# Causal attention and butterfly feed-forward on 8 cores: head pairs in the two row halves of the array

## The chip, the cores and the metric

One Trainium2 chip, all 8 of its cores. Every core runs the same program on its own 256 query rows, with no traffic between cores. The metric is the device time of the slowest core in microseconds. Cores 0 to 3 are one die, 4 to 7 the other.

## What is computed

One layer over x of shape (1, 2048, 128), float32. Attention with 16 heads of 8 dimensions; every head's query and key has an amplitude (softplus of a projection, divided by its root mean square over the head) and a phase (pi times tanh of another projection):

```python
q_cos, q_sin = q_amp * cos(q_phi), q_amp * sin(q_phi)      # the same for k
scores = (q_cos @ k_cos.T + q_sin @ k_sin.T) / sqrt(8) * exp(score_log_scale)
attn = softmax(where(causal, scores, -inf));  out = (attn @ v) @ Wo.T
x = layernorm(x + out)
h = butterfly(x @ W_exp + b_exp, up_weights)               # 9 stages, hidden width 512
x = layernorm(x + butterfly(gelu(h + up_bias), down_weights) @ W_con + b_con + down_bias)
```

The butterflies are linear, so the kernel folds them into two weight matrices while it runs.

## The kernel before, in words

**Data.** Core r holds the queries r, r+8, r+16 and so on, 256 of them, and all 2048 keys. Queries and keys stand in one row of 2304 columns (`ALL`), cut into 5 units of 512 columns (the last has 256): unit 0 holds the queries and key tiles 0 and 1, units 1 to 3 four key tiles of 128 each, unit 4 the last two.

**Set-up.** For each unit TensorE projects amplitudes and phases, ScalarE and VectorE make softplus, the root mean square (one `Ln` and one `Exp` for each unit, `rms_log` and `rms_exp`, L621 to L642), tanh, sine and cosine, and VectorE multiplies (`turn`, L876) and splits each value in two fp16 parts (`split`, L883). GpSimd makes three units' squares (`square`, L741). The parts are then moved within the on-chip memory by DMA to `kq` (L324 on SP's queue, and four for the queries on GpSimd's, L752): 48 partitions (three products of parts, cosine and sine, 8 dimensions) by 16 heads by 2304 columns. Each of these DMAs writes 8 partitions of `kq`. The buffer `parts` holds two units, so `split` of unit u waits until unit u-2 has been placed (L888).

**Attention.** A query tile of 256 columns against key tile kt needs only the columns from 16 kt on (`EDGE`), so widths fall from 256 to 16. The work is cut in 42 slots. A slot is some heads of one key tile, two PSUM banks of scores. `scores` (L448) issues, for each bank, one matmul for each head (L467, 48 rows deep) and one that adds the causal mask on the diagonal (L470, identity times a bias, 128 rows deep). ScalarE takes the exponential of both banks in one instruction (L656). `values` (L473) multiplies the probabilities with v, with a column of ones for the sums (L494): 9 output columns for each head, four heads in four strips of 32 columns of the array. There are two score buffers (`NSLOT`), so scores of slot n wait for the exponential of slot n-2 (L461). `values` runs three slots behind (`LAG`). The order of TensorE is written out: scores(n), values(n-3), then what `STEPS` (L65) puts behind slot n: the products that fold the butterflies (`up_lo`, `up_mid`, `down_mid`, `down_lo`, L392 and L403, each full 128 by 128 float32 products in a burst), transposes, and the first query tile's way to the layer norm. In slots 0 and 1 six matmuls of zeros each (`keep_warm`, L367) stand in for `values`, and two mean-square products (L361) stand in slots 2 and 4.

Units 1, 2, 3 and 4 are first needed at slots 8, 24, 34 and 40 (`begins`, L111, L449 to L451).

**VectorE's list** (L1005 to L1061) is one order: the conversion of all units, then `value_load` of a flag and a branch over `row_maxima` (not taken by these inputs), then the feed-forward pieces, then the tail.

**Tail.** After the last `values` TensorE leaves its branch (L571) and comes, past the other branch, to L581: matmuls of zeros, transpose, Wo, layer norm, hidden layer, gelu, second product, layer norm, store. Each step waits with an instruction of its own for a semaphore.

Of the kernel before, what the change touches and what calls it, by code (L numbers as in the profile page):

```python
# [19 lines left out]
BF16 = mybir.dt.bfloat16  # L20
F16 = mybir.dt.float16
# [13 lines left out]
EDGE = P // NCORES  # L35
QT = NQ // P
# [12 lines left out]
ROWS = len(PRODUCTS) * 2 * HD  # L49
# [5 lines left out]
CROWS = ROWS + NMAX  # L55
# [4 lines left out]
LAG = 3  # L60
SOFTPLUS_IS_LINEAR = 20.0
V_ORDER = (2, 3, 1, 4, 0)
RMS_AFTER = ((3, 4), (4, 6))

STEPS = ((("up_lo", 0), 15), (("up_lo", 1), 16), (("up_mid", 0), 18), (("up_mid", 1), 19), (("up_turn",), 27), (("down_mid",), 32),  # L65
         (("o_turn", 0), 33), (("down_lo",), 34), (("attn_turn", 0), 35), (("wo", 0), 36), (("x1_turn", 0), 39), (("hidden", 0), 44), (("o_turn", 1), 44))
WARM = 60
WARM_BETWEEN = 6
SAFE_LOG_SCALE = 2.5
BEHIND = -1.0e30  # L70

NORMS = (0, 1, 0, 1)
# [10 lines left out]
class Slot:  # L83

    def __init__(self, n, pieces, used):
        self.n, self.pieces, self.used = n, pieces, used


def make_slots():
    slots = []  # L90
    for kt in range(KT):
        w = NQ - EDGE * kt
        per_bank = min(BANK // w, H // 2)
        h = 0
        while h < H:
            take = min(2 * per_bank, H - h)
            half = take // 2
            pieces = [(h + i, kt, i // half, (i % half) * w, w) for i in range(take)]
            slots.append(Slot(len(slots), pieces, half))
            h += take  # L100
    return slots


def layer(nc, xT, xq, w_in, wo, log_scale, log_scale_rows, lead, max_lead, up_x, down_x, lo_coef, mid_coef, hi_coef,
# [4 lines left out]
    for sl in slots:  # L109
        first_slot.setdefault(sl.pieces[0][1], sl.n)  # L110
    begins = {first_slot[TILES[u][0]]: u for u in range(NU)}  # L111


    misc_order = [("msq", 3), ("msq", 4)]

    misc_order += [s for s, n in STEPS]
    end_order = [("attn_turn", 1), ("wo", 1), ("y", 0), ("x1_turn", 1), ("y", 1)]
    misc_order += end_order
    misc = {s: (i % 2, i // 2) for i, s in enumerate(misc_order)}
    second_half = first_slot[P // EDGE]  # L120


    after = {n: [] for n in range(last + LAG + 1)}
    place_at = {("msq", 3): 2, ("msq", 4): 4}
    place_at.update(STEPS)
    at = 0
    for s in misc_order:
        if s in end_order:
            continue
        at = place_at[s] = max(at, place_at[s])  # L130
        after[at].append(s)

    with ExitStack() as ctx:
# [11 lines left out]
        lead_sb = sb("lead_sb", [P, EDGE])  # L145
        scale_sb = sb("scale_sb", [P, H])
# [5 lines left out]
        in16 = sb("in16", [P, EDGE])  # L152
        over16 = sb("over16", [P, P // EDGE])
        same_head = sb("same_head", [P, HD, H])
        half_pi = sb("half_pi", [P, 1])
        rms_eps = sb("rms_eps", [P, 1])
        edge_bias = sb("edge_bias", [P, EDGE], BF16)
# [6 lines left out]
        phase = sb("phase", [P, ALL])  # L164
        cosf = sb("cosf", [P, ALL])
# [4 lines left out]
        prob = sb("prob", [P, NPROB, 2, BANK])  # L170
# [18 lines left out]
        o_sb = sb("o_sb", [P, 2, BANK])  # L189
# [14 lines left out]
        max_bias = cosf[:, 0:S // 2]  # L204
# [4 lines left out]
        row_fill = prob[0:NMAX, 0, :, :].rearrange("p a b -> p (a b)").bitcast(F16)  # L209
        ident_bf = sb("ident_bf", [P, P], BF16)  # L210
# [8 lines left out]
        scale_loaded, lead_loaded, coef_loaded, ffn_loaded, tail_loaded = (  # L219
# [28 lines left out]
        def split_count(u, part, cs):  # L248

            return 2 * NSPLIT * u + 2 * part + cs + 1  # L250
# [14 lines left out]
        def by_pool(u, part, cs, a, b):  # L265

            return u == 0 and b == NQ
# [850 lines left out]
```

## Time and profile before

| | us |
|---|---|
| three timed runs | 166.34, 164.53, 169.83 (median 166.34) |
| profiled execution, first to last instruction of the slowest core (core 1) | 164.3 |
| the same, all cores | 152.0 (core 6) to 164.3 |
| TensorE busy on core 1 | 139.6 (85%) |
| ScalarE / VectorE / GpSimd busy on core 1 | 63.4 / 58.1 / 43.8 |

The files give the profiled execution by its span alone; its own time as a run is not listed, so the median of the three stands beside it, 2.0 us above the span. The page profiles one execution on its slowest core; the trace holds all eight. Matmuls are pipelined, so durations of single ones overlap, and a busy TensorE is not one at its peak.

### The profile page before, as it was taken

How to read it: one execution, taken by the hardware profiler on the slowest of the kernel's cores; microseconds unless marked ns; L12 is line 12 of the kernel's file. 1: busy time of each engine (PE TensorE's matmuls, PEld its weight loads, DVE VectorE, ACT ScalarE, POOL GpSimd, SP SyncE). 2: the span in 40 equal slices, each digit the busy share in tenths (PEclk: the TensorE clock that was granted, in tenths of full speed). 3: DMA queues.
4: the chain of work that ended last, by engine and by line, in shares of the span. 5: the costliest groups of instructions: out<-in, count | busy, mean ns of one | idle time of the engine just before them, and what ended most of it. 6: DMA issues, size and time to landing. Idle time of an engine off the chain costs nothing.

```text
span 164.3 us, 3214 instructions; the slowest of 8 cores (152.0 to 164.3 us)
## 1 busy us (share of the span) xinstructions
PE 139.6 (85%) x1123; PEld 72.9 (44%) x1123; DVE 58.1 (35%) x128; ACT 63.4 (39%) x92; POOL 43.8 (27%) x120
## 2 busy tenths in 40 slices
PE   5739980993799999999999999999999999826980
PEld 3316370682341222222444433454475767714960
DVE  3075579978600028400020298110012132110351
ACT  2071998550234345444413144523432244250030
POOL 2084588998987820000000000000000001000111
PEclk9986999699655555555555555555555599995696
DMA  3885001685555555555600000000000000000001
GB/s 81 232 214 197 36 0 38 61 74 52 51 57 62 58 59 72 65 65 76 76 18 0 0 0 4 0 4 0 0 0 4 2 4 2 6 10 4 0 5 31
DMA packets 7542, 7.06 MB, mean 43 GB/s; under 512 B 1248, under 2 KB 6512, under 8 KB 7520
## 3 DMA queue, kind: packets, MB, share of 16 engines
q1 hardware_dynamic: 6512, 5.52, 23.6%
q0 software_dynamic: 432, 1.00, 2.4%
q10 hardware_dynamic: 576, 0.27, 0.8%
q8 instruction: 11, 0.18, 0.5%
q14 instruction: 11, 0.09, 0.2%
HBM read 3.12 MB, written 0.13 MB: 20 GB/s over the span
## 4 chain that ended last, share of the span: by engine, by line
PE 71%; DMA 11%; issue 6%; DVE 4%; ACT 2%; POOL 2%; SPq 1%; POOLq 0%; DVEq 0%; ACTq 0%
PE ps_s L467 23%; PE ps_o L494 20%; PE ps_s L470 8%; DMA kq<-parts 5%; DMA xT_sb<-xT 5%; PE ps_o L367 5%; PE ps_m L392 3%; PE ps_m L403 2%; PE ps_m L445 2%; PE ps_m L361 2%; DVE parts L896 1%; PE ps_s L353 1%; POOL kq L752 1%; DVE cosf L874 1%; PE ps_m L418 1%
## 5 line engine op out<-in xcount | busy, mean ns | idle before, releaser
L656 ACT ACTIVATE prob<-ps_s 128x960 f32<-128x960 f32 (+11 forms) x42 | 36.2, 862 | 67.5 <-PE ps_s L470 67.5
L467 PE MATMUL ps_s<-kq 48*128 48x256 f16 (+15 forms) x256 | 42.7, 289 | 3.7 <-DMA kq<-parts 3.7
L494 PE MATMUL ps_o<-prob,v_ext 128*9 128x256 f32 (+15 forms) x512 | 35.1, 384 | 0.6 <-issue 0.6
L826 POOL TENSOR_TENSOR rstd<-lnv,minus_half 128x1 f32<-128x1 f32 x4 | 2.2, 558 | 100.9 <-DVE lnv L956 100.9
L467 PEld LDWEIGHTS ps_s<-kq 48*128 48x128 f16 x256 | 15.2, 107 | 27.2 <-issue 24.8
L367 PE MATMUL ps_o<-zeros 128*128 128x256 bf16 x117 | 18.3, 321 | 6.5 <-issue 4.6
L470 PEld LDWEIGHTS ps_s<-edge_bias,ident_bf 128*128 128x128 bf16 x84 | 8.7, 103 | 21.8 <-issue 20.8
L470 PE MATMUL ps_s<-edge_bias,ident_bf 128*128 128x32 bf16 (+5 forms) x84 | 18.1, 215 | 0.0
L367 PEld LDWEIGHTS ps_o<-zeros 128*128 128x128 bf16 x117 | 13.0, 114 | 9.6 <-issue 6.7
L494 PEld LDWEIGHTS ps_o<-prob,v_ext 128*9 128x9 f32 x512 | 9.2, 95 | 4.6 <-issue 1.9
L1041 DVE COPY up_feat<-ps_m 128x258 f32<-128x258 f32 x4 | 1.7, 426 | 22.1 <-PE ps_m L392 22.1
L353 PE MATMUL ps_s<-xT_sb,w_sb 128*128 128x512 f32 (+1 forms) x12 | 6.1, 623 | 3.8 <-DMA xT_sb<-xT 2.7
L868 DVE SCALAR_TENSOR_TENSOR amp<-soft,amp 128x512 f32<-128x512 f32 (+1 forms) x5 | 3.0, 607 | 17.4 <-ACT soft L638 17.0
L361 PE MATMUL ps_s<-soft,same_head 128*128 128x512 f32 x6 | 4.1, 770 | 4.8 <-POOL soft L743 4.8
L296 POOL TENSOR_TENSOR fly_a<-lo_mat,lo_sb 128x32 f32<-128x32 f32 x16 | 6.7, 437 | 5.2 <-DMA hi_sb<-hi_coef 4.0
L296 POOL TENSOR_TENSOR fly_b<-lo_mat,lo_sb 128x32 f32<-128x32 f32 x16 | 6.6, 432 | 0.0
L709 ACT ACTIVATE hidT<-ps_s,up_bias_sb 128x128 f32<-128x128 f32 x4 | 1.3, 364 | 11.3 <-PE ps_s L591 11.2
L353 PEld LDWEIGHTS ps_s<-xT_sb,w_sb 128*128 128x128 f32 x12 | 2.2, 209 | 6.5 <-issue 6.4
L605 ACT ACTIVATE soft<-soft 128x512 f32<-128x512 f32 (+1 forms) x5 | 2.9, 577 | 4.7 <-DVE soft L850 4.6
L298 POOL TENSOR_TENSOR lo_mat<-fly_a,fly_b 128x64 f32<-128x64 f32 x8 | 4.2, 522 | 1.1
L874 DVE SCALAR_TENSOR_TENSOR cosf<-phase 128x512 f32<-128x512 f32 (+1 forms) x5 | 3.9, 802 | 1.3 <-ACT phase L612 1.1
L618 ACT ACTIVATE cosf<-cosf,half_pi 128x512 f32<-128x512 f32 (+1 forms) x5 | 3.4, 675 | 2.3 <-DVE cosf L874 2.3
(131 smaller groups left out, 159.8 us busy)
## 6 DMA issues: line engine op xcount, KB each, us to landing
kq<-parts SPq DMA_DIRECT2D x20, 128.0 KB
xT_sb<-xT SPq DMA_DIRECT2D x4, 256.0 KB, 5.1
kq<-parts SPq DMA_DIRECT2D x10, 64.0 KB
lo_sb<-lo_coef POOLq DMA_DIRECT2D x1, 512.0 KB, 6.4
up_feat<-up_x SPq DMA_DIRECT2D x1, 258.0 KB, 8.0
w_sb<-w_in ACTq DMA_DIRECT2D x2, 128.0 KB, 6.7
down_feat<-down_x SPq DMA_DIRECT2D x1, 256.0 KB, 6.9
kq<-parts POOLq DMA_DIRECT2D x4, 64.0 KB, 7.0
```

What stands on the lines that cost most here:

```text
L296: ins = eng.tensor_tensor(pairs(t)[:, :, o, :], pairs(y)[:, :, i, :], w[:, :, :, o_step * o + i_step * i], ALU.mult)
L298: total(eng.tensor_tensor(y, ta, tb, ALU.add))
L353: ins = pe.matmul(bank[:, a:a + cols.stop - cols.start], w_sb[:, 2 * kind + is_key, :], xT_sb[:, cols], start=True, stop=True)
L361: return pe.matmul(bank[:, 0:WIDTH[u]], same_head[:, :, :].rearrange("p d h -> p (d h)"), soft[:, UNITS[u]], start=True, stop=True)
L367: pe.matmul(ps_o[:, 1, 0:NQ], zeros[:, 0:P], zeros[:, 0:NQ], start=True, stop=True)
L392: ins = pe.matmul(m[:, i * (D + 1):(i + 1) * (D + 1)], wide[:, 0, 2 * s[1] + i, :], up_feat[:, 2 * s[1] + i, :], start=True, stop=True)
L467: pe.matmul(ps_s[:, 2 * s + b, col:col + w], kq[0:rows, h, NQ + kt * P:NQ + (kt + 1) * P], kq[0:rows, h, EDGE * kt:NQ], start=(i == 0), st ...
L470: ins = pe.matmul(edge, ident_bf[:, :], edge_bias[:, None, :].broadcast_to([P, used, EDGE]), start=False, stop=True)
L494: ins = pe.matmul(ps_o[32 * j:32 * j + VW, blk // 2, c + EDGE * kt:c + NQ], v_ext[:, kt, h, :], prob[:, sl.n % NPROB, b, col:col + w], sta ...
L618: act.activation(cosf[:, c], cosf[:, c], ACT.Sin, scale=-math.pi, bias=half_pi[:, 0:1])
L656: ins = act.activation(prob[:, sl.n % NPROB, :, 0:w], ps_s[:, 2 * s:2 * s + 2, 0:w], ACT.Exp, scale=DOWN)
L874: dve.scalar_tensor_tensor(out=cosf[:, c], in0=phase[:, c], scalar=-1.0, in1=phase[:, c], op0=ALU.mult, op1=ALU.max).then_inc(phase_abs, 1)
```

## The change

Heads are taken in pairs, and the two heads of a pair stand in the two halves of the partitions: `kq` becomes 128 partitions (16 for each of six rows used, and two rows of zeros filled by two DMAs) by 8 pairs. Each score matmul is 64 rows deep; two of them, one for each half, go to the two banks. The mask is one product of 64 rows for each half. A placing DMA now writes 16 partitions, every eighth. `parts` holds all five units.

The set-up is ordered anew: squares on ScalarE and VectorE, the mean squares of four units in four column strips of one bank, one `Ln` and one `Exp` for the four, then a product that spreads the result to all dimensions. Unit 0 alone is converted ahead of attention; units 1 to 4 are converted beside it, in VectorE's list among the feed-forward pieces. The folding products are cut in pieces, one behind each slot, each as four products of 32 output columns in the strips that `values` uses. The order of key tiles changes: the wide tiles 0 to 7, then the pairs of slots of tiles 8 to 11 with the narrow tiles 15 to 12 between. `values` runs two slots behind; the second half's sums have a bank of their own. The tail stands within the branch, and its waits are carried by the instructions. The slots' counts and widths are as before (42).

```diff
-NSLOT = 2 ... LAG = 3
+LAG = 2
+MASK_UP = 60000.0
-STEPS = ((("up_lo", 0), 15), (("up_lo", 1), 16), (("up_mid", 0), 18), (("up_mid", 1), 19), (("up_turn",), 27), (("down_mid",), 32),
+STEPS = ((("up_lo", 0), 5, 0), (("up_lo", 1), 7, 1), (("up_mid", 0), 14, 0), (("up_mid", 1), 16, 1),
+         (("down_mid",), 19, 0), (("down_lo",), 25, 1), (("up_turn",), 29, 0), (("o_turn", 0), 34, 0), (("attn_turn", 0), 37, 0), (("wo", 0), 39, 0))
+END_STEPS = ((("x1_turn", 0), 0), (("hidden", 0), 0), (("y", 0), 1))
+PIECES = {"up_lo": 2, "up_mid": 2, "down_mid": 4, "down_lo": 4, "up_turn": 2, "o_turn": 2}
-WARM = 60
-WARM_BETWEEN = 6
+WARM = 12
...
-        parts = sb("parts", [P, 2, 2, NSPLIT, BANK], F16)
-        kq = sb("kq", [CROWS, H, ALL], F16)
+        parts = sb("parts", [P, NU, NSPLIT, 2, BANK], F16)
+        kq = sb("kq", [P, HP, ALL], F16)
...
+        def row(x):
+            return kq[x:P:XROWS, :, :]
...
# SP
+            for x in range(MAXROW, XROWS):
+                sp.dma_start(row(x)..., zeros[0:P // XROWS, None, :].bitcast(F16).broadcast_to(...)).then_inc(kq_zeroed, 16)
-                            sp.dma_start(kq[r:r + HD, :, a:b], parts[:, u % 2, cs, part, a - UNITS[u].start:b - UNITS[u].start]).then_inc(placed[u], 16)
+                            sp.dma_start(row(2 * n + cs)[:, :, a:b], parts[:, u, part, cs, a - UNITS[u].start:b - UNITS[u].start]).then_inc(placed[u], 16)
...
# TensorE
+            def by_strips(out_, weights, data, start=True, stop=True):
+                for j in range(P // STRIP):
+                    of = slice(STRIP * j, STRIP * (j + 1))
+                    ins = pe.matmul(out_[of, :], weights[:, of], data, start=start, stop=stop)
+                return ins
...
-                for bank in (0, 1):
-                    for i, (h, kt, b, col, w) in enumerate(p for p in sl.pieces if p[2] == bank):
-                        pe.matmul(ps_s[:, 2 * s + b, col:col + w], kq[0:rows, h, NQ + kt * P:NQ + (kt + 1) * P],
-                                  kq[0:rows, h, EDGE * kt:NQ], start=(i == 0), stop=False)
-                    ins = pe.matmul(edge, ident_bf[:, :], edge_bias[:, None, :].broadcast_to([P, used, EDGE]), start=False, stop=True)
+                for i, g, col in sl.pairs():
+                    for j in (0, 1):
+                        of = slice(HALF * j, HALF * (j + 1))
+                        ins = pe.matmul(ps_s[:, 2 * s + j, col:col + w], kq[of, g, NQ + kt * P:NQ + (kt + 1) * P],
+                                        kq[of, g, EDGE * kt:NQ], start=(i == 0), stop=(i == sl.used - 1 and not mask_here))
+                if mask_here:
+                    for j in (0, 1):
+                        ins = pe.matmul(edge, mask_keys[of, :], mask_cols[of, None, :].broadcast_to([HALF, sl.used, EDGE]), start=False, stop=True)
...
+            def early():
+                pe.wait_ge(v_taken, 1)
+                spread(4)
+                make_values(4)
+                keep_warm(WARM, ps_s[:, 0, :])
+                pe.wait_ge(tanh_done, 3)
+                make_values(0)
+                keep_warm(WARM, ps_s[:, 0, :])
+                pe.wait_ge(tanh_done, 4)
+                spread(3)
+                pe.wait_ge(tanh_done, NU)
+                make_values(2)
+            def finish():
+                keep_warm(6, ps_s[:, 3, :])
+                step(("x1_turn", 0), 0)
+                for blk in range(H // GH):
+                    ins = turn_sums(ps_s[:, 0, :], 1, (blk,)).wait_op(sums_added, blk // 2 + 1, "sem-ge")
+                ins.then_inc(end_made, 1)
+                step(("hidden", 0), 0)
...
+                early()
+                keep_warm(2 * WARM, ps_s[:, 0, :])
+                attention(True)
+                finish()
-            keep_warm(5)
-            step(("attn_turn", 1))
-            keep_warm(7)
-            step(("wo", 1))
-            step(("y", 0))
-            keep_warm(14)
-            step(("x1_turn", 1))
-            keep_warm(7)
...
# ScalarE
+            def rms(g):
+                n, w = STRIP * len(GROUPS[g]), WIDTH[GROUPS[g][0]]
+                act.activation(rinv[0:n, g, 0:w], ps_s[0:n, g, 0:w], ACT.Ln, scale=1.0 / HD, bias=rms_eps[0:n, 0:1]).then_inc(msq_log, 1)
+                act.activation(rinv[0:n, g, 0:w], rinv[0:n, g, 0:w], ACT.Exp, scale=-0.5).then_inc(rms_done, 1)
...
# VectorE
+            def units_beside(n):
+                if n == 0:
+                    turn(1)
+                    split_hi(1)
+                    split_lo(1)
+                elif n == 5:
+                    turn(2)
+                elif n == 10:
+                    split_hi(2)
+                    split_lo(2)
...
+            def feed_forward_beside(n):
+                if n == 4:
+                    hi_stage(1, down_feat[:, :, :], 1, down_hi_done)
+                elif n == 7:
+                    take_up("up_lo", 0)
+                elif n == 8:
+                    hi_stage(1, down_feat[:, :, :], 0, down_hi_done)
+                elif n == 9:
+                    take_up("up_lo", 1)
...
+            with dve.If(flag < 1):
+                beside_exps(True)
+                finish()
```

## Rows read from the trace of the kernel before

**Rows 1.** The page: its first line, and TensorE's granted clock in 40 slices.
```profile
span 164.3 us, 3214 instructions; the slowest of 8 cores (152.0 to 164.3 us)
PEclk9986999699655555555555555555555599995696
```
**Rows 2.** The page's part 4: the chain that ended last, by line.
```profile
PE ps_s L467 23%; PE ps_o L494 20%; PE ps_s L470 8%; DMA kq<-parts 5%; DMA xT_sb<-xT 5%; PE ps_o L367 5%; PE ps_m L392 3%; PE ps_m L403 2%; PE ps_m L445 2%; PE ps_m L361 2%; DVE parts L896 1%; PE ps_s L353 1%; POOL kq L752 1%; DVE cosf L874 1%; PE ps_m L418 1%
```
**Rows 3.** The page's part 5: attention's groups, busy us and mean ns of one.
```profile
L656 ACT ACTIVATE prob<-ps_s 128x960 f32<-128x960 f32 (+11 forms) x42 | 36.2, 862 | 67.5 <-PE ps_s L470 67.5
L467 PE MATMUL ps_s<-kq 48*128 48x256 f16 (+15 forms) x256 | 42.7, 289 | 3.7 <-DMA kq<-parts 3.7
L494 PE MATMUL ps_o<-prob,v_ext 128*9 128x256 f32 (+15 forms) x512 | 35.1, 384 | 0.6 <-issue 0.6
```
**Rows 4.** Stretches of core 1; last three columns: granted clock, DMA share, GB/s.
```profile
39.00:42.00 3.00, 0.00 (x0) 0.00 (x0) 2.33 (x5) 0.00 (x0) 2.71 (x7) 1.00 0.53 48
42.00:60.00 18.00, 17.77 (x80) 5.61 (x80) 2.13 (x4) 6.77 (x8) 14.03 (x49) 0.51 0.57 58
```
**Rows 5.** Core 1, chain in order of time: start, us, what; one slot and a burst.
```profile
42.23 0.58 PE ps_s L467 x2
43.62 1.28 PE ps_o L367 x6
...
59.69 0.51 PE ps_s L467 x2
60.34 0.51 PE ps_s L467 x2
61.00 0.97 PE ps_o L494 x8
```
**Rows 6.** Core 6 at the upper clock: TensorE and ScalarE in one slot.
```profile
54.14 0.92 ACT L656 ACTIVATE prob<-ps_s 128x896 f32<-128x896 f32 x1 [0.44 <-PE ps_s L470]
54.45 0.36 PE L467 MATMUL ps_s<-kq 48*128 48x224 f16 x2
55.28 0.59 PE L494 MATMUL ps_o<-prob,v_ext 128*9 128x240 f32 x8
```
**Rows 7.** Stalls in attention: core 6, then two stretches of core 2.
```profile
60.86 0.34 PE L467 MATMUL ps_s<-kq 48*128 48x208 f16 x2 [2.36 <-issue]
77.01 0.43 DVE L1041 COPY up_feat<-ps_m 128x258 f32<-128x258 f32 x1 [10.31 <-issue]
...
59.00:60.00 1.00, 0.34 (x6) 0.12 (x2) 0.00 (x0) 0.70 (x1) 0.84 (x3) 1.00 0.56 53
61.00:62.00 1.00, 1.00 (x9) 0.32 (x5) 0.00 (x0) 0.71 (x1) 0.00 (x0) 0.50 0.56 64
```
**Rows 8.** Core 6: SP's issues to kq, and their landing.
```profile
23.40 48.07 SPq L324 DMA_DIRECT2D kq<-parts  x30
DMA to landing us min/median/max: 4.1/5.3/7.0
```
**Rows 9.** Core 1, how attention comes to start: squares, issues, landing.
```profile
27.54 3.44 POOL L743 TENSOR_TENSOR soft<-amp 128x512 f32<-128x512 f32 x3 [0.20 <-POOL lo_mat L298]
27.81 1.52 DVE L896 TENSOR_TENSOR parts<-phase,parts 128x512 f16<-128x512 f32 x1
32.82 8.95 DMA kq<-parts
```
**Rows 10.** Core 1, the tail: chain in order of time.
```profile
142.77 0.32 PE ps_o L494 x20
...
144.75 4.60 issue
149.35 1.23 PE ps_o L367 x5
...
150.79 1.49 PE ps_o L367 x7
...
161.53 0.34 DVE x L959
```

More of the change, by code:

```diff
@@ L83, with __init__, pairs, heads @@
 class Slot:
-    def __init__(self, n, pieces, used):
-        self.n, self.pieces, self.used = n, pieces, used
+    def __init__(self, n, kt, first, used):
+        self.n, self.kt, self.first, self.used = n, kt, first, used
+        self.w = NQ - EDGE * kt
+        self.span = used * self.w
+    def pairs(self):
+        return [(i, self.first + i, i * self.w) for i in range(self.used)]
+    def heads(self):
+        return [(2 * g + j, j * self.span + col) for i, g, col in self.pairs() for j in (0, 1)]
 def make_slots():
-    slots = []
+    by_tile = []
     for kt in range(KT):
[L92 to L104, printed above, removed]
+        most = min(BANK // (NQ - EDGE * kt), HP)
+        need = -(-HP // most)
+        g = 0
+        of_tile = []
+        for i in range(need):
+            take = -(-(HP - g) // (need - i))
+            of_tile.append((kt, g, take))
+            g += take
+        by_tile.append(of_tile)
+    order = [x for of_tile in by_tile[:P // EDGE] for x in of_tile]
+    several = [x for of_tile in by_tile[P // EDGE:] if len(of_tile) > 1 for x in of_tile]
+    single = [x for of_tile in reversed(by_tile[P // EDGE:]) if len(of_tile) == 1 for x in of_tile]
+    for i, x in enumerate(several):
+        order.append(x)
+        order.extend(single[i:i + 1])
+    return [Slot(n, kt, g, take) for n, (kt, g, take) in enumerate(order)]
+def layer(nc, xT, xq, w_in, wo, log_scale, log_scale_rows, lead, lead_rows, max_lead, up_x, down_x, lo_coef, mid_coef, hi_coef,
           up_bias, out_biases, out):
@@ L669, in _ @@
             act.wait_ge(consts_ready, 1)
-            softplus(0)
-            softplus(1)
+            for u in range(NU):
+                softplus(u)
+                if u in (1, 2):
+                    square(u - 1)
             act.wait_ge(scales_split, 1)
@@ new lines, in units_first, with beside_exps, finish @@
+            def units_first():
+                for u in (1, 2, 3, 4):
+                    turn(u)
+                    split_hi(u)
+                    split_lo(u)
+            def beside_exps(with_units):
+                dve.wait_ge(keep_ready, 1)
+                for sl in slots:
+                    if with_units:
+                        units_beside(sl.n)
+                    else:
+                        mask(sl)
+                    feed_forward_beside(sl.n)
+            def finish():
+                scale(1, x1, x1).then_inc(x1_ready, 1)
+                add_sums()
+                turn_x1(0)
+                attend_second()
+                turn_attn(1)
+                add_bias(0)
+                add_wo(1)
+                second = measure(1, x1)
+                scale(second, x1, x1).then_inc(x1_ready, 1)
+                turn_x1(1)
+                add_bias(1)
+                add_y(0)
+                third = measure(0, x2)
+                scale(third, x2, x2).then_inc(x2_ready, 1)
+                add_y(1)
+                scale(measure(1, x2), x2, x2).then_inc(x2_ready, 1)
@@ L1014, in _ @@
-            softplus(1)
             bound(3)
+            softplus(2)
+            square(2)
             bound(4)
+            softplus(3)
+            square(3)
+            scale_queries()
+            softplus(4)
+            square(4)
+            edges()
             normalise(0)
-            for u in (2, 3, 4):
-                softplus(u)
             absolute_phase(0)
+            values(1)
             absolute_phase(1)
+            turn(0)
+            split_hi(0)
             absolute_phase(2)
-            turn(0)
```

859 lines of the change are left out of this document (455 added, 404 removed).

## The prediction

> **What bounds the kernel now.** The page's first line gives a span of 164.3 us on core 1 [rows 1]. The runs' median, 166.3, lies 2.0 above it; I sum against the span and add 2.0 at the end. Next I read the chain that ended last: the scores (L467) have 23% of the span, the masks (L470) 8%, the products with v (L494) 20% [rows 2], that is 37.8, 13.1 and 32.9 us. ScalarE's 42 exponentials are busy for 36.2 us and wait for scores [rows 3]. So TensorE sets attention's pace on this core. In time, attention starts at 42.2 [rows 5] and its last product with v ends at 143.1 [rows 10]: 42.2 us of set-up, 100.9 of attention, 21.2 of tail.
>
> Then the clock. TensorE idles from 39 to 42, and from 42 on is granted half speed, 1.2 GHz [rows 4], through slice 31 of 40, about 131 us [rows 1]. Within that stretch one slot reads: two pairs of score matmuls with a mask behind each, 59.69 to 61.00, and 0.97 for v, 2.28 us in all [rows 5]. Core 6 begins attention with no such pause, at 2.4 GHz, and a slot lasts some 1.35 us there; its scores' pairs take 0.36 (width 224) where core 1 has 0.51 (width 240) [rows 5, 6]. It falls to the lower level after idling 2.36 us, and core 2 after idling two thirds of one microsecond [rows 7]. On core 6 two waits of another kind hold attention: the DMAs that place the keys, 30 issues over 48 us, 1.6 us each [rows 8], and a VectorE gap of 10.3 us put down to issue, just behind its branch [rows 7]. Core 1 is too slow to meet them. A faster TensorE will.
>
> **The change part by part.**
>
> *Score pairs.* Two heads stand in two row halves. If they run side by side, 256 score matmuls cost as 128: 37.8 to 18.9, and 84 masks as 42: 13.1 to 6.5. Removed: 25.4 us at the present clock. No row shows two row halves together; the nearest shows column strips together: 8 products of 384 ns each [rows 3] within 0.97 us [rows 5], 3.1 us of work. Bounds: nothing saved if they run in turn, 25.4 if side by side; I take 25.4, as L494 is the nearest row. More than half could go where a switch of shape between L467 and L470 costs something now, less than half where narrow slots are bound by issue; I let these cancel.
>
> The page "TensorE: Matmul & The Clock Gate" of the Trainium skill, Part 3, reports 3.07 times for four row tiles, so tiles lose something against the ideal. By that share of 0.77 two would give 1.54 times, and 50.9 would become 33.1 instead of 25.5, 7.6 us more; no row of this trace shows it.
>
> *What leaves attention.* The two mean-square products (L361, 2% or 3.3 us [rows 2]) go to the set-up, and twelve matmuls of zeros (two bursts of 1.28 [rows 5]) go, as `values` starts one slot earlier: 5.8 us together. It can be less, 3.3, if slot 0's exponential is waited for instead.
>
> *Folding products in strips.* They stream the same columns, four strips together, so 5% of the chain (L392, L403 [rows 2]) stays 8 us; at worst, in turn, four times that, 25 more. I take 0 by the L494 row. What is new is that each is one piece a slot, so ScalarE's scores come at an even pace.
>
> *Attention at the lower level:* 100.9 - 25.4 - 5.8 = 69.7. *At the upper level* ScalarE binds. Its 36.2 us [rows 3] with no gap are the floor; with core 6's gap of 0.44 a slot [rows 6] they are 54.7. Two buffers and a wait carried by the instruction put it between: 45.
>
> *Which level.* Attention starts after 24 matmuls of zeros and `early`, so I expect a warm start. Slots 0 to 11 then cost about 1.1 (an exponential of 1.02 or less and a short gap) instead of 2.28/2 + 0.49 = 1.63 (half of the 1.31 us of scores and masks, and 0.97 [rows 5]): 12 x 0.53 = 6.4 us gained. At slot 8 TensorE meets unit 1, which VectorE converts only beside attention, and a pause there is what took core 6 and core 2 down [rows 7]. The slowest of eight cores is the one on which this happens and nothing raises it again. Attention: 69.7 - 6.4 = 63.3.
>
> *Placing.* Core 6's 1.6 us for each DMA is longer than an issue, and the DMA share during it is 0.57 [rows 4]. Writing 16 partitions instead of 8 may raise that share: a unit of six DMAs then takes between 9.6 (nothing changes) and 9.6 x 0.57 = 5.5 us. The page "DMA: Bandwidth & Descriptors" of the Trainium skill (section on why a semaphore counts to 16) says that the outer dimensions of both sides set the number of engines; by it 8 engines become 16 and the lower figure holds. The two zero rows add 1.2 MB on SP's queue, issued in the idle time before the parts; 0, at worst 4 us ahead of the first scores.
>
> *Start.* Now the last query parts leave VectorE at 29.3, GpSimd is held by three squares to 31.0, issues to 32.8, and the landing ends 8.95 later, at 41.8 [rows 9]. The squares go elsewhere and the list for unit 0 is no shorter (one `Ln` and one `Exp` for four units save time, but tanh waits for all units' softplus), so the parts are out at about 29.5, issued by 30.7; with core 6's landings of 4.1 to 7.0 [rows 8] the first scores come at 34.8 to 37.7, with core 1's 8.95 at 39.7. I take 36: 6.2 us gained.
>
> *Tail.* TensorE's 4.60 us put down to issue stand where it leaves its branch and passes the other; then 1.23 of zeros before the transpose, and 1.49 before Wo [rows 10]. The attention rows were ready at 145.5, so 5.0 us go with the first two and about 1.0 with the third. The first tile's x1 transpose and hidden product now stand in the tail, partly beside VectorE's sums: +0.8. Some 20 waits lose their own instruction, 0 to 0.1 each: -0.5. What is dropped in zeros may leave the last products at the lower clock, 0 to +1. VectorE and TensorE now jump over the other branch behind their last work; beside the store that is free, and at most about 4.6 - 2.4 = 2.2 if the end waits for it. 21.2 - 6.0 + 0.8 - 0.5 = 15.5.
>
> *Sum:* 36 + 63.3 + 15.5 = 114.8 of span, and 2.0 around it: 116.8, say **117 us**. Its own range: 106 (the upper level for most slots) to 128 (the lower level throughout, 121.2 + 2.0, and a start at 39.7).
>
> **The rivals.**
>
> *A. The upper level holds on every core.* For it: the array's two halves are both in use now, unit 1 may land in time, and no burst stops ScalarE. Against: a fall after a pause as short as core 2's [rows 7]. Then ScalarE binds: 36 + 45 + 15.5 + 2.0 = 98.5, from 94 to 106.
>
> *B. The halves don't run side by side.* Nothing in the profile excludes it. 36 + (100.9 - 5.8) + 15.5 + 2.0 = 148.6; 138 to 158, as a partly warm start can help.
>
> *C. VectorE's gap comes again.* The 10.3 us on core 6 follow VectorE's `value_load` and branch, at a time when keys are being placed [rows 7]. The new list has that branch in front of all of units 1 to 4. For it: the same place. Against: the body is now taken and not passed over. Unit 1 is then ready 10 us late, slot 8 waits that long and the clock falls: 117 + 10 = 127, 122 to 135.
>
> *D. Halves in turn, and each change of half drained.* TensorE would finish one half's matmul before it starts the other's. Then the 289 ns of one [rows 3] replace the 148 of the chain (37.8/256): 256 x 0.141 = 36 us on B, 185 us, slower than before. It decides from (166.3 - 148.6)/256 = 69 ns for each change on. For it: a matmul's duration really is longer than its spacing. Against: the four strips of L494 are changed at each product and show no such wait. The page "TensorEngine Tiling (Array Packing)" of the Trainium skill, Key Properties, says that changing the tiling mode drains the array; the halves keep one mode, and by that rule only the step from scores to v and back pays.
>
> **Chances.** The forecast 0.50; A 0.26; B 0.11; C 0.09; D 0.04. The range of eight in ten: 97 to 134. It holds the forecast, most of A and nearly all of C, and leaves B and D out. A measurement of this kernel tells about 2% from no change. Faster by more than 2%: 0.50 + 0.26 + 0.11 + 0.09 = 0.96 less 0.01 for a B made worse = 0.95; within 2%: 0.01; slower: 0.04.
>
> **What would show it.** Right: scores of a wide slot at 1.2 GHz take 0.65 us instead of 1.31, or at 2.4 GHz the exponentials follow each other within 0.2 us; first scores between 35 and 38; the last products with v to the store in 15 to 16 us, without the gap of 4.6; DMA share near 1 while keys are placed. Wrong: two halves whose spacing is that of one; a gap of VectorE behind its branch; TensorE idle at slots 8, 24 or 31 for unit 1, 2 or 4 for more than 3 us; a clock at the upper level through all of attention (then A); first scores after 40.

## The result and the profile after

The changed kernel takes 101.7 us (median of five, 100.1 to 102.7), the kernel before beside it 168.3 (164.5 to 169.9): a ratio of 0.606, 95% interval 0.591 to 0.621. The forecast was 117 us in a range of 97 to 134. The time lies nearer to rival A's 98.5, given 0.26, than to the likeliest case. Executions of every kernel fall in two states, and the medians below are over both; in the faster one alone they are 100.3 us for the changed kernel, 101.0 for halves_in_turn, 102.8 for one_half (profiled in the slower one), 99.6 and 99.5 for the two without zeros ahead, 101.7 for each kernel with other pieces and 100.1 for units_first, while half_of_48_rows_no_zeros has no execution in it.

The page: its first line, TensorE's granted clock in 40 slices, the chain by engine, and three groups of attention on core 7, the slowest.

```profile
span 98.8 us, 3134 instructions; the slowest of 8 cores (95.6 to 98.8 us)
PEclk9999999999669999997599999999999999997596
PE 43%; DVE 18%; DMA 12%; issue 10%; SPq 7%; ACT 1%; DVEq 1%; POOL 1%; POOLq 1%
L725 ACT ACTIVATE prob<-ps_s 128x1024 f32<-128x1024 f32 (+10 forms) x42 | 35.2, 862 | 16.8 <-PE ps_s L522 16.0
L516 PE MATMUL ps_s<-kq 64*128 64x256 f16 (+15 forms) x256 | 15.6, 226 | 4.3 <-DMA kq<-parts 2.9
L522 PE MATMUL ps_s<-mask_cols,mask_keys 64*128 64x32 f16 (+3 forms) x84 | 8.1, 186 | 0.0
```

Against [rows 1]: a span of 98.8 for 164.3, and the lower level in two short dips (one ahead of attention, one at slot 8) and in the tail instead of from slice 10 to slice 31. Against [rows 3]: the exponentials take what they took, but wait 16.0 us for scores where they waited 67.5, and the 256 score matmuls are busy for 15.6 us instead of 42.7.

TensorE in time on core 7: a slot at the upper level, the wait at slot 8, a slot at 1.2 GHz, and one after the level came back. Columns: start, us, what, in brackets the idle time before it and what ended it.

```profile
39.09 0.38 PE L516 MATMUL ps_s<-kq 64*128 64x240 f16 x4
39.31 0.18 PE L522 MATMUL ps_s<-mask_cols,mask_keys 64*128 64x32 f16 x2
39.42 0.62 PE L549 MATMUL ps_o<-prob,v_ext 128*9 128x256 f32 x8
...
45.55 0.37 PE L516 MATMUL ps_s<-kq 64*128 64x224 f16 x4 [2.28 <-DMA kq<-parts]
45.74 0.19 PE L522 MATMUL ps_s<-mask_cols,mask_keys 64*128 64x32 f16 x2
45.86 0.95 PE L549 MATMUL ps_o<-prob,v_ext 128*9 128x240 f32 x8
...
47.18 0.56 PE L516 MATMUL ps_s<-kq 64*128 64x224 f16 x4
47.52 0.24 PE L522 MATMUL ps_s<-mask_cols,mask_keys 64*128 64x32 f16 x2
47.69 0.99 PE L549 MATMUL ps_o<-prob,v_ext 128*9 128x240 f32 x8
...
49.72 0.37 PE L516 MATMUL ps_s<-kq 64*128 64x224 f16 x4
```

Four scores and two masks last 0.31 us at the upper level (45.55 to 45.86, width 224) and 0.51 at the lower (47.18 to 47.69). Before, four scores and two masks of width 224 took 0.83 us at the upper level (54.45 to 55.28 [rows 6]) and 1.31 at the lower (59.69 to 61.00 [rows 5], width 240). The dip is seen too: at slot 8 TensorE waits 2.28 us for unit 1, the level falls, and by 49.7 the matmuls are at the upper one again. In stretches (last three columns: granted clock, DMA share, GB/s):

```profile
35.00:50.00 15.00, 11.75 (x180) 5.18 (x178) 12.60 (x16) 10.15 (x11) 10.57 (x17) 0.89 0.20 54
50.00:65.00 15.00, 14.54 (x316) 7.84 (x314) 11.24 (x18) 12.99 (x17) 0.00 (x0) 1.00 0.41 108
65.00:80.00 15.00, 13.16 (x408) 8.56 (x405) 3.60 (x7) 10.69 (x13) 0.00 (x0) 1.00 0.13 30
```

All eight cores do the same in this execution: a wait of 2.3 to 2.8 us at slot 8, a fall, and the upper level again 3.4 us after the fall. From 50 to 65 us TensorE is busy for 14.54 of 15 us and the exponentials for 12.99. The gaps between exponentials are short and end with a mask of TensorE, and TensorE waits for no exponential there. So TensorE still sets the pace, with ScalarE close behind; later, with narrow slots, nothing is full.

```profile
49.23 6.08 ACT L725 ACTIVATE prob<-ps_s 128x896 f32<-128x896 f32 x7 [0.52 <-PE ps_s L522]
55.59 0.81 ACT L725 ACTIVATE prob<-ps_s 128x768 f32<-128x768 f32 x1 [0.28 <-PE ps_s L522]
56.58 2.42 ACT L725 ACTIVATE prob<-ps_s 128x768 f32<-128x768 f32 x3 [0.17 <-PE ps_s L522]
```

The tail on core 7: the last products with v, the transpose, and TensorE's last two groups.

```profile
83.14 0.47 PE L549 MATMUL ps_m<-prob,v_ext 128*9 128x80 f32 x16 [0.17 <-ACT prob L725]
83.54 0.83 PE L422 MATMUL ps_s<-zeros 128*128 128x256 bf16 x6
84.20 0.27 PE L477 MATMUL ps_m<-ident,x 128*128 128x128 f32 x1
84.31 0.60 PE L492 MATMUL ps_s<-ident,o_sb 128*128 128x128 f32 x4
...
90.19 1.97 PE L620 MATMUL ps_s<-x1T,up_w 128*128 128x128 f32 x8 [0.38 <-DVE x1T L1063]
91.95 1.91 PE L622 MATMUL ps_o<-down_feat,hidT 128*128 128x128 f32 x8
```

The 4.60 us put down to issue [rows 10] are gone. By these views core 1 before and core 7 after compare so:

| stage | before | forecast | rival A | after |
|---|---|---|---|---|
| start to first scores | 42.2 | 36 | 36 | 35.15 |
| attention | 100.9 | 63.3 | 45 | 48.5 |
| tail | 21.2 | 15.5 | 15.5 | 15.2 |
| around the span | 2.0 | 2.0 | 2.0 | 2.9 to the median |

Of 65.5 us of span, 7.1 come from the start, 52.4 from attention and 6.0 from the tail.

### The profile page after: what moved, and what is told of

The parts are those of the page before. It is cut to its first block, busy times and chain, and to the rows that moved or that the text cites. A ratio compares the mean times of both kernels' runs of the same rounds, so it can differ in the third digit from the quotient of the medians.

```text
span 98.8 us, 3134 instructions; the slowest of 8 cores (95.6 to 98.8 us)
## 1 busy us (share of the span) xinstructions
PE 81.1 (82%) x1189; PEld 48.5 (49%) x1189; DVE 56.8 (57%) x114; ACT 60.0 (61%) x87; POOL 29.7 (30%) x72
## 4 chain that ended last, share of the span: by engine, by line
PE 43%; DVE 18%; DMA 12%; issue 10%; SPq 7%; ACT 1%; DVEq 1%; POOL 1%; POOLq 1%
DMA xT_sb<-xT 7%; PE ps_s L516 7%; SPq L370 7%; PE ps_o L549 6%; DMA kq<-parts 5%; PE ps_s L422 5%; PE ps_m L549 4%; PE ps_s L399 3%; PE ps_s L416 3%; PE ps_s L433 3%; DVE amp L922 2%; DVE trig L935 2%; PE ps_m L416 2%; PE ps_m L428 2%; PE ps_s L409 2%
## 5 line engine op out<-in xcount | busy, mean ns | idle before, releaser
L725 ACT ACTIVATE prob<-ps_s 128x1024 f32<-128x1024 f32 (+10 forms) x42 | 35.2, 862 | 16.8 <-PE ps_s L522 16.0
L516 PE MATMUL ps_s<-kq 64*128 64x256 f16 (+15 forms) x256 | 15.6, 226 | 4.3 <-DMA kq<-parts 2.9
L549 PE MATMUL ps_o<-prob,v_ext 128*9 128x256 f32 (+7 forms) x256 | 17.8, 349 | 0.0
L516 PEld LDWEIGHTS ps_s<-kq 64*128 64x128 f16 x256 | 6.7, 94 | 15.0 <-issue 14.8
L422 PE MATMUL ps_s<-zeros 128*128 128x256 bf16 x71 | 11.5, 326 | 1.9 <-DVE zeros L1203 1.9
L422 PEld LDWEIGHTS ps_s<-zeros 128*128 128x128 bf16 x71 | 8.2, 117 | 3.9 <-issue 1.8
L522 PE MATMUL ps_s<-mask_cols,mask_keys 64*128 64x32 f16 (+3 forms) x84 | 8.1, 186 | 0.0
L549 PE MATMUL ps_m<-prob,v_ext 128*9 128x128 f32 (+7 forms) x256 | 6.3, 226 | 1.4 <-issue 1.2
L935 DVE TENSOR_TENSOR trig<-trig,amp 128x1024 f32<-128x1024 f32 (+1 forms) x5 | 5.6, 1126 | 1.3 <-DVE amp L922 1.0
L943 DVE TENSOR_TENSOR parts<-trig,parts 128x1024 f16<-128x1024 f32 (+1 forms) x5 | 5.7, 1136 | 0.4
## 6 DMA issues: line engine op xcount, KB each, us to landing
kq<-zeros SPq DMA_DIRECT2D x2, 576.0 KB, 11.5
```

The source lines that it names most:

```text
L422: pe.matmul(bank[:, 0:NQ], zeros[:, 0:P], zeros[:, 0:NQ], start=True, stop=True)
L516: ins = pe.matmul(ps_s[:, 2 * s + j, col:col + w], kq[of, g, NQ + kt * P:NQ + (kt + 1) * P], kq[of, g, EDGE * kt:NQ], start=(i == 0), stop ...
L522: ins = pe.matmul(edge, mask_keys[of, :], mask_cols[of, None, :].broadcast_to([HALF, sl.used, EDGE]), start=False, stop=True)
L549: ins = pe.matmul(of_sums, v_ext[:, kt, h, :], prob[:, sl.n % NPROB, at:at + sl.w], start=False, stop=final)
L725: ins = act.activation(prob[:, sl.n % NPROB, 0:2 * sl.span].rearrange("p (b q) -> p b q", b=2), ps_s[:, 2 * s:2 * s + 2, 0:sl.span], ACT.E ...
L935: dve.tensor_tensor(trig[:, :, c], trig[:, :, c], amp[:, None, c].broadcast_to([P, 2, WIDTH[u]]), ALU.mult).then_inc(turned, 1)
```

## The experiments

### Do two halves run side by side?

**halves_in_turn.** Within a slot all matmuls of half 0 are issued, its mask, then those of half 1.

```diff
-for i, g, col in sl.pairs():
-    for j in (0, 1):
+for j in (0, 1):
+    for i, g, col in sl.pairs():
         ins = pe.matmul(ps_s[:, 2 * s + j, ...], kq[of, g, ...], ...)
+    if mask_here: (mask of half j)
```

> The kernel after, with the score matmuls issued half by half: all pairs of half 0 and its mask, then those of half 1, so that two neighbours are in the same half and can't run together. The results are the same. Theory 1 (the two halves run side by side, and that is most of the gain): four score matmuls of a wide slot take about 0.45 us at the upper clock instead of 0.22; a wide slot is then 0.45 + 0.2 + 0.55 = 1.2 us against the exponential's 1.0, so the upper clock hides most of it: 104 to 109 us where the clock stays up. Theory 2 (the paired halves are also what raises the clock again after the wait at slot 8): the granted clock stays at the lower level from about 45 us on, slots cost about 2 us, and the time is 125 to 140 us. Rival (order does not matter, the gain comes from spacing and the mask): within 1 us of the kernel after, 100 to 103.

It took 101.3 us (100.7 to 102.1), which is what was expected if the order does not matter. Starts of single matmuls on core 7 in a slot of width 240, from the trace (us, line):

```
changed kernel, width 256:  38.200 38.203 38.320 38.323 L516   38.429 38.432 L522   38.538 L549
halves_in_turn, width 240:  38.054 38.064 38.167 38.177 L516   38.270 38.280 L520   38.386 L549
```

In the changed kernel the two of a pair start 3 ns apart. In halves_in_turn the first matmul of half 1 is issued fourth, and still it starts 10 ns behind the first, ahead of the second of half 0. The trace does not name the half of a matmul. I read it by the next kernel, where all four are of one half and start 0.10 to 0.11 us apart: two that start 10 ns apart must be of different halves. So each half works off its own matmuls, the expectation that neighbours of one half would stand in each other's way was wrong, and the order within a slot is no lever. The order as such tests nothing about the pairing; the next kernel does.

This run shows one thing more. Every core waits 2.0 to 2.9 us at slot 8, but the level falls on five of the eight only; core 5 waits 2.80 us and stays at the upper level. So such a wait does not take the level down each time.

**one_half.** Both matmuls of a pair, and both masks, read partitions 0 to 63. The kernel leaves out the scores of the other half's heads and makes those of the first half twice, so the amount of work stays.

```diff
-of = slice(HALF * j, HALF * (j + 1))
+of = slice(0, HALF)
```

> Both score matmuls of a pair, and both masks, read partitions 0 to 63, so that neighbours need the same row half of the array; the scores of the other half's heads are replaced by these, and the amount of work stays what it was. Theory 1 (two halves really run together, and an array in which both work is what brings the clock back after the pause at slot 8): each pair takes its time twice (at the upper clock about 0.22 us more a wide slot), and after the pause at slot 8 the granted clock stays at 1.2 GHz through attention, as it does on core 1 of the kernel before: 43 us to slot 8, about 75 for the rest of attention, 15.5 of tail, 3 around it: 130 to 142. Theory 2 (the clock comes back whatever the halves do): 9.5 us of scores and some 1.5 us of masks more on TensorE, partly in its idle time beside the exponentials: 104 to 111, clock back at the upper level by 50 us. If the pairs gave nothing at all: 101 to 102.

It took 104.6 us (102.8 to 109.4). On its core 2:

```profile
46.98 0.54 PE L516 MATMUL ps_s<-kq 64*128 64x224 f16 x4 [1.25 <-DMA kq<-parts]
47.36 0.20 PE L522 MATMUL ps_s<-mask_cols,mask_keys 64*128 64x32 f16 x2
47.49 0.59 PE L549 MATMUL ps_o<-prob,v_ext 128*9 128x240 f32 x8
```

Scores and masks of a slot of width 224 at the upper level last 0.51 us, against 0.31 with two halves and 0.83 before. So 0.20 us of a slot is what side by side brings, and the larger part, 0.32, was won already in one half: it goes with masks of 64 rows behind all four scores, in place of masks of 128 rows between scores of 48. Starts of single matmuls, core 2 of one_half and core 6 of the kernel before:

```
one_half, width 240:   44.374 44.486 44.589 44.691 L516   44.794 44.822 L522   44.925 L549
before, width 224:     54.447 54.554 L467   54.742 L470   54.864 54.970 L467   55.159 L470   55.279 L494
```

Before, each mask starts 0.19 us behind the last score and the next matmul 0.12 us behind the mask; in one_half the steps are 0.10, 0.03 and 0.10. The page "TensorEngine Tiling (Array Packing)" of the Trainium skill, Key Properties, says that a change of tiling mode drains the array; the kernel before changed from 48 rows to 128 and back twice a slot, and 0.32 us a slot is what that form costs here. That the change of depth is the whole of it is argued: no run changed the masks alone.

Attention lasts 50.0 to 51.6 us on seven cores, against 47.2 to 48.8. But on these seven the level never fell, and they waited at slot 8 only 0.3 to 1.4 us, while the paired kernel waited longer and fell on every core. The three paired cores that did not fall (halves_in_turn) need 45.8 to 46.8. So the pairing is worth some 3 us of the 66 as the kernel stands, and 4 to 5 where the level stays up; without the zeros ahead, below, it is 6.6 us of the time.

Theory 2 came true in the main: 104 to 111 were expected. The clock comes back with one half as well, but on the one core where this can be seen not as fast: core 2, the only one that fell, stayed at 1.2 GHz for 13.7 us where the paired kernels need 3.4 or 6.9, and its span is 107.8 us. One core of one execution shows little; the next kernels, without the zeros, show it on all.

### What brings the clock back?

**no_zeros_ahead** leaves out the matmuls of zeros ahead of attention (two bursts in `early`, one before `attention`), so that attention begins at the lower level; **in_turn_no_zeros** does it on halves_in_turn.

```diff
-keep_warm(WARM, ps_s[:, 0, :])       # twice in early()
-keep_warm(2 * WARM, ps_s[:, 0, :])
```

> The kernel after without the 48 matmuls of zeros ahead of attention; the rest is the same. Theory (attention as changed raises the clock by itself within some 3 to 4 us): the first slots run at the lower level, then the upper one returns; 1 to 3 us more than the kernel after, 102 to 105. Rival (what my prediction said: once down, nothing raises it): the lower level until the tail, slots of 1.65 us, 120 to 128 us.

> Both edits: halves in turn, and no matmuls of zeros ahead of attention. If the paired halves raise the clock, this one stays at the lower level through attention on most cores: 125 to 140 us. If something else does (products with v in all strips, the folding pieces), the clock comes back as in the run without zeros: 105 to 112 us.

99.6 us (99.3 to 101.4) and 99.6 (99.0 to 99.9), where halves_in_turn on the same chip took 101.3. So leaving the zeros out costs nothing, as I had expected it to (1 to 3 us), and may save 1.5 us, which is under the 2% that can be told for certain. Both expectations for in_turn_no_zeros, 125 to 140 and 105 to 112, missed: neighbours in one half do not keep the halves from working side by side. On core 7 of no_zeros_ahead:

```profile
33.00:36.00 3.00, 2.25 (x19) 0.75 (x18) 1.92 (x3) 2.87 (x3) 2.71 (x6) 0.50 0.00 0
36.00:39.00 3.00, 3.00 (x36) 0.74 (x28) 2.90 (x4) 1.32 (x2) 2.57 (x5) 0.61 0.28 71
39.00:42.00 3.00, 3.00 (x62) 1.64 (x62) 2.55 (x4) 2.78 (x4) 2.57 (x5) 1.00 0.73 197
```

Attention itself raises the level, 5 to 8 us after its first scores on every core. On core 7 those stand at 32.4 instead of 35.15, where 24 matmuls of zeros held them up.

**one_half_no_zeros** is one_half without the zeros; **half_of_48_rows_no_zeros** lets its scores read 48 rows, as before.

```diff
-of = slice(0, HALF)
+of = slice(0, 48)      # scores only
```

> As one_half (scores and masks of both halves taken from partitions 0 to 63), and without the matmuls of zeros ahead of attention, so that attention begins at the lower clock. Theory 1 (only both halves at work raise the clock): it stays at 1.2 GHz from the first scores until the slots become narrow: 33.5 + 95 + 15.5 + 3 = 147, range 138 to 152. Theory 2 (the clock comes back whatever the halves do, within some 5 to 9 us as with paired halves): 103 to 111.

> As one_half_no_zeros, and the score matmuls read 48 rows of one half (partitions 0 to 47) in place of 64, as many as each score matmul of the kernel before; 16 of the 64 rows of every score are left out. The length of a matmul goes by its columns, so the work takes as long as there. Theory 1 (the rows that the scores keep busy decide whether the level comes back: paired halves of 64 rows came back from a cold start some 5 to 9 us after the first scores, one half of 64 rows some 12 to 17 us after, and the kernel before, with 48 rows, stayed at 1.2 GHz for 87 us): the level stays at 1.2 GHz well beyond 60 us, the time is 115 to 150. Theory 2 (rows don't matter; something else of the kernel before held the level down, its 128-row masks, its full-width pieces or the length of its stage at one level): back at the upper level by 50 us, 105 to 108 as one_half_no_zeros (106.2).

106.2 us (105.5 to 106.9), and 119.7 (112.8 to 132.4). Both leave out the scores of the other half's heads, and the second also a quarter of each score's rows. First core 1 of the one, then core 2 of the other:

```profile
42.00:48.00 6.00, 6.00 (x57) 3.00 (x55) 1.40 (x2) 2.91 (x3) 5.14 (x12) 0.50 0.23 64
48.00:51.00 3.00, 3.00 (x40) 1.82 (x36) 2.38 (x4) 1.03 (x2) 0.15 (x1) 0.66 0.00 0
51.00:85.00 34.00, 34.00 (x712) 23.57 (x704) 16.56 (x27) 24.52 (x30) 0.00 (x0) 1.00 0.23 60
```

```profile
51.00:66.00 15.00, 15.00 (x136) 7.79 (x128) 6.12 (x8) 7.07 (x8) 0.00 (x0) 0.50 0.40 106
66.00:69.00 3.00, 3.00 (x47) 1.88 (x44) 0.25 (x1) 1.62 (x2) 0.00 (x0) 0.74 0.00 0
69.00:85.00 16.00, 16.00 (x307) 11.24 (x305) 8.35 (x15) 11.13 (x14) 0.00 (x0) 1.00 0.12 28
```

| scores use | upper level after first scores |
|---|---|
| two halves of 64 rows (two runs, 16 cores) | 5.0 to 8.1 us |
| one half of 64 | 11.5 to 16.3 us |
| one half of 48 (8 cores of one execution) | 6.8 to 33.8 us, by core |
| kernel before: 48, masks of 128, full-width pieces | 88.7 us on core 1 [rows 1, 4]; the others 58 to 82 us after a fall |

TensorE is busy without a gap in the last stretches of all of these, at either level. Being busy is not enough. From two halves to one, and from 64 rows to 48, the level comes back later and less surely. In the second step only the rows change, and the ranges overlap: core 1 came back after 6.8 us, three cores after more than 31. Each theory was half right: theory 1's order held (its times for the one half did not), theory 2 failed for 48 rows. What separates the last two lines of the table, masks, pieces or the rest, was not tried.

### What of the feed-forward pieces?

**pieces_full_width** makes each piece one matmul of 128 output columns instead of four in strips; **pieces_in_bursts** puts all pieces of a step behind its last slot.

```diff
-for j in range(P // STRIP):
-    ins = pe.matmul(out_[of, :], weights[:, of], data, ...)
+return pe.matmul(out_, weights, data, ...)
```
```diff
-    after[n + i].append((s, i))
+    after[n + pieces(s) - 1].append((s, i))
```

> The kernel after with every folding piece (and Wo of the first query tile) as one product of 128 output columns instead of four of 32 in the strips; the placing of the pieces stays. Theory (strips take no less time, they only spare a change of shape): 16 pieces, at the upper clock 0.33 us each either way, plus at most two changes of 0.1 us each: 0 to +2 us, 101 to 104. Rival (strips are what keeps TensorE's queue running): +0.3 us or more for each of 17 pieces, 106 or more.

> All pieces of a feed-forward step stand behind the last of its slots instead of one behind each. Theory 1 (a burst of 8 to 16 strip matmuls, 0.8 to 1.6 us at the upper clock, starves ScalarE once in each step, since a slot has only some 0.1 to 0.2 us of slack at its widest): 1 to 4 us slower, 102.5 to 105.5. Rival (two score buffers cover a burst, and narrow slots are TensorE's anyway): 101 to 102.

101.8 us (101.5 to 102.7) and 101.9 (101.6 to 104.1): neither moves the time by the 2% that can be told. Strips cost nothing, as I had taken, and the even pace that I had credited to the pieces is too small to be told from nothing.

### Who is late at slot 8?

The chain there: VectorE comes 0.98 us after its last product through `value_load` and branch to unit 1, at 36.94; SP issues six DMAs from 39.08 on; the last lands at 45.3.

```profile
36.94 1.27 DVE L935 TENSOR_TENSOR trig<-trig,amp 128x1024 f32<-128x1024 f32 x1 [0.98 <-DVE amp L922]
...
39.08 4.46 SPq L370 DMA_DIRECT2D kq<-parts  x6
```

**units_first** calls `units_first()` ahead of VectorE's feed-forward list.

```diff
-beside_exps(True)
+units_first()
+for sl in slots:
+    feed_forward_beside(sl.n)
```

> VectorE converts units 1 to 4 for attention ahead of its feed-forward list. Theory 1 (TensorE waits at slots 8 and 31 for VectorE's late conversion): the wait of 2.3 us at slot 8 falls to 1 us or less, that of slot 31 is gone, and with the clock's dip at slot 8 as much as 3 to 4 us leave the time: 97.5 to 100. Rival (the feed-forward pieces, now later, make TensorE wait in turn, or ScalarE sets the pace anyway): 101 to 104, with waits of L428 or L460 for VectorE or GpSimd of 2 us or more in the trace.

101.0 us (99.5 to 103.2), and the wait at slot 8 stayed, 2.88 us on core 2. My expectation was wrong in its premise: unit 1 was the first item behind the branch already, so only units 2 to 4 moved, and of these only unit 4 had been waited for (0.59 us on core 7, 1.26 on core 6). That wait is gone; waits of 0.6 to 0.95 us for the folding pieces came in its place.

**unit_1_before_branch_no_zeros** moves unit 1 ahead of the branch and of normalise(2), and unit 4 from slots 22 and 24 to slot 17; **only_unit_1_before_branch** leaves unit 4 alone. Both are without the zeros.

```diff
 normalise(1)
+turn(1); split_hi(1); split_lo(1)
 normalise(2)
 ... (branch)
-if n == 0: turn(1); split_hi(1); split_lo(1)
```

> The changed kernel without the zeros ahead of attention, with VectorE converting unit 1 before normalise(2) and before the branch, and unit 4 at slot 17 ahead of its feed-forward stages. Theory 1 (the wait at slot 8 hangs on VectorE's start of unit 1, 34.5 us in no_zeros_ahead, behind a branch that costs 0.98 us): unit 1's first product starts at about 32.9, slot 8 waits 1.6 us less or not at all on every core, no second fall of the clock; 97.5 to 99, 1 to 2 us below no_zeros_ahead (99.6). Rival (SP's six issues of 0.55 to 0.6 us each bound the placing and start no earlier, or slot 1 waits for normalise(2), which now comes 3 us later): 99.5 to 102.

> The changed kernel without the zeros ahead of attention and with unit 1 converted before normalise(2) and the branch; unit 4 stays where the changed kernel has it. Theory 1 (moving unit 1 took away slot 8's wait of up to 2.9 us, and moving unit 4 gave it back as a wait of 2.1 to 2.5 us for down_feat, behind which the clock fell on four cores): no wait for unit 1 on any core, the wait of the down_lo pieces for VectorE 0.5 to 1.4 us as in no_zeros_ahead, no second fall of the clock, slowest core 94 to 96.5 of span: 96.5 to 98.5 us. Rival (the slowest core is slow for its own reason, a later start or a late rise of the clock, and not for slot 8): 99 to 100.

99.75 us (98.7 to 103.6) and 99.96 (99.3 to 101.3), where 97.5 to 99 and 96.5 to 98.5 were expected: no better than no_zeros_ahead. In both the wait at slot 8 is gone from every core. In its place, first on core 3 of the one, then on core 4 of the other:

```profile
61.62 0.66 PE L428 MATMUL ps_m<-down_feat,lo_wide 128*32 128x128 f32 x8 [2.45 <-DVE down_feat L1028]
```

```profile
69.32 0.38 PE L516 MATMUL ps_s<-kq 64*128 64x16 f16 x16 [2.39 <-DMA kq<-parts]
```

With unit 4 early, some 2 us of work stand ahead of the feed-forward stages, and the pieces wait for these; with unit 4 late, the cores that are now early wait for it at slot 31. Either wait takes the level down once more, on four cores and on two. So a gain at slot 8 is given back later, and neither place tried for unit 4 is free of a wait. no_zeros_ahead remains the simplest of the three versions near 99.7; no difference between the three can be told, and the step from the changed kernel to them is under 2%.

### The tail's branch, on the kernel before

**before_tail_in_branch** moves TensorE's tail of the kernel before inside its branch.

```diff
     attention(ROWS, after)
+    tail()
```

> The kernel before with TensorE's tail moved inside its branch, and nothing else. Theory 1 (the 4.6 us put down to issue come from leaving the branch and passing the other): the gap of 4.60 us before the second o_turn is gone, the tail (from the end of the last product with v) falls from 21.2 to 15.5 to 17, and the time by 4 to 5.5 us against the kernel before of the same chip. Rival (the gap is fetching of instructions that comes with the tail's code wherever it stands, or the tail's other engines are late anyway): the gap stays or another wait takes its place, time within 1 us of before.

160.8 us (157.0 to 165.4), with the kernel before at 166.5 on that chip. On core 4:

```profile
141.05 2.54 PE L494 MATMUL ps_o<-prob,v_ext 128*9 128x64 f32 x128
143.67 1.50 PE L435 MATMUL ps_m<-x1T,up_w 128*128 128x128 f32 x8
145.00 0.60 PE L418 MATMUL ps_m<-ident,o_sb 128*128 128x128 f32 x4
```

The gap is gone; in the kernel before it lasts 2.7 to 4.8 us on the eight cores. From the last product with v to the end it takes 15.6 to 15.9 us on all eight cores, where the kernel before takes 19.5 to 21.3 and the changed kernel 13.9 to 15.2. By the medians of the cores (20.6, 15.7 and 14.4 us) this alone is 4.9 of the tail's gain of 6.2. What the waits carried by the instructions bring by themselves was not tried.

## Why the prediction was right and wrong

**What bounds it, the pairing, the start and the tail: right.** TensorE set the pace at the lower level, the halves run side by side, and the start and the tail came within 0.9 and 0.3 us of the forecast.

**The step that failed** is "The slowest of eight cores is the one on which this happens and nothing raises it again". The first half of it came true on every core: TensorE meets unit 1 at slot 8, waits, and the level falls. But it is back in 3.4 us. I had carried over what core 1 did for 88.7 us, as if a low level were kept by the stage and not by what the matmuls in it look like. no_zeros_ahead shows the opposite: attention starts at 1.2 GHz and climbs out by itself. That step accounts for most of the 14.8 us between 63.3 and 48.5; the rest is the pairs, below.

**Rival A** had 45 for attention and 98.5 in all. That it came so near is in part luck: its condition, the upper level on every core, was met on none, and its reason, that ScalarE then binds, was not either, as ScalarE waited for TensorE's masks all through attention. Its 3.5 us too few would be covered by the two waits on core 7 for units (2.9 us) and by the 3.4 us at the lower level; how they share was not taken apart.

**Score pairs: right in sign, too small.** I took 25.4 us as half of 50.9. At the lower level a slot of width 256 takes 0.45 us for scores and masks (core 7 of no_zeros_ahead, 32.37 to 32.82) and 0.91 in one_half_no_zeros (core 1, 34.40 to 35.31), a factor of 2.0; with products with v behind the masks it is 0.56 (36.72 to 37.28) and 1.01 (39.61 to 40.62), a factor of 1.8. So the halves lose next to nothing. The 3.07 for four row tiles that the page "TensorE: Matmul & The Clock Gate" of the Trainium skill reports in Part 3 did not carry over to two: the 7.6 us that I worked out by it did not appear. Against before a slot with v behind it falls to 0.56 from 1.31 (59.69 to 61.00 [rows 5], width 240), so to well under the half; "I let these cancel" put the switch between 48 and 128 rows at nothing, and what one half alone saves is the larger gain at the upper level (0.32 against 0.20 us a slot) and the smaller one at the lower (some 0.3 against 0.45).

**Pieces at 0:** held; the bound of 25 us was far off.

**Placing.** I gave a unit of six DMAs 5.5 to 9.6 us, by a share that would rise from 0.57. It takes 6.2 (39.08 to 45.3), inside the bounds, but by luck. The 1.6 us for each DMA [rows 8] were misread: on core 6 of the kernel before the 30 issues stand in five groups of six, most of them 0.6 to 0.8 us long, and SP waits for parts between the groups. And the share did not rise: it was 0.54 from 42 to 45 us, and at that share the rate was 148 GB/s, against 58 before [rows 4]. The landings of [rows 8] are those of GpSimd's four DMAs; the same four now take 2.5 us (median) instead of 5.3. SP's six issues take 0.54 to 0.6 us each but for one of 1.36, 4.5 us in all, and are now the longer part.

```profile
kq<-parts SPq DMA_DIRECT2D x20, 128.0 KB, 2.7
kq<-parts POOLq DMA_DIRECT2D x4, 64.0 KB, 2.5
kq<-zeros SPq DMA_DIRECT2D x2, 576.0 KB, 11.5
42.00:45.00 3.00, 1.27 (x30) 0.59 (x22) 2.55 (x4) 1.44 (x2) 2.85 (x3) 1.00 0.54 148
```

**Start: 36 taken, 35.15 measured on core 7, 33.2 to 36.6 over the cores.** What ended the wait on core 7 was not the landing that I had summed up but the zeros; without them the cores begin at 31.9 to 35.7.

**Tail: 15.5 taken, 15.2 measured,** 13.9 to 15.2 over the cores. The term of 5.0 is borne out by before_tail_in_branch; the four small ones were not taken apart.

**Its own range** of 106 to 128 ends too high: its terms for the upper end, 121.2 + 2.0 and a start 3.7 later, add up to 126.9.

**Rivals B and D** fell with one_half and the 3 ns between the starts, **C** with VectorE's gap of 0.98 us behind its branch where 10.3 was feared. Beside the waits for units no wait of TensorE in attention on core 7 reached 1 us, except 1.20 put down to issue at 80.4.

## What to carry to other kernels

Where a core stays at the lower clock level while TensorE never rests, look at how much of the array each matmul uses before reaching for matmuls of zeros: fuller matmuls brought the level back here within 8 us of the first scores, and the zeros ahead then gained nothing. Keep one shape of row tile through an inner loop; masks of another depth between the scores went with 0.32 us a slot here, where running two heads in turn cost 0.20 (both at the upper level). Before moving work ahead in one engine's list, see what of it is already first, and who waits for what it is moved past.

## What the runs showed of the hardware, unexpected

- The level came back 5 to 8 us after the first scores with two halves of 64 rows, 12 to 16 with one half, and 7 to 34 with 48 rows of one half, though in the last stretch before the rise TensorE was without a gap in each.
- A wait of 2.0 to 2.9 us at slot 8 took the level down on all eight cores of the changed kernel and on five of eight with the order changed; 2.80 us left it up on one.
- Matmuls for different row halves overtake each other: one issued fourth started 10 ns behind the first and 103 ns ahead of the one issued second.
- At the same DMA share (0.54 and 0.57), writing 16 partitions in place of 8 moved 148 GB/s instead of 58.
- With the tail behind the end of one branch and past another, TensorE stood still for 2.7 to 4.8 us on eight cores; with the tail inside the branch it did not.
